# Products inside four fields: three mixed couples per eight fields in place of four, a split table load and a shorter one-hot ring

## The chip, the cores and the metric

One core of one Trainium2 chip runs the whole kernel. The metric is the device time of one execution in microseconds; times are medians of several runs. The engines are TensorE (PE, matmuls; PEld its weight loads), VectorE (DVE), ScalarE (ACT), GpSimd (POOL) and SyncE (SP), which issues most transfers.

## The reference, cut to what matters

```python
e = jnp.stack([tbl_0[ids[:, 0]], ..., tbl_31[ids[:, 31]]], axis=1)   # (512, 32, 64)
row, col = np.triu_indices(32, k=1)                                  # 496 products
z = jnp.einsum('bni,oni,bno->bn', e[:, row], kernel, e[:, col])      # kernel (64, 496, 64)
h = jnp.concatenate([z, dense_ctx], axis=1)                          # (512, 512)
h = jnp.maximum(h @ W_top1 + b_top1, 0.0)
h = jnp.maximum(h @ W_top2 + b_top2, 0.0)
y = h @ W_top3
```

For a batch of 512, 32 fields are looked up in tables of 1,000 to 125,000 rows of 64 numbers. Each two fields have a 64 x 64 matrix and give one number per example, the product of one embedding, the matrix and the other. The 496 numbers and 16 dense ones go through three layers. All is float32.

## The kernel before, in words

**Layout.** Embeddings lie transposed in `e_pair`: 16 pairs of fields, a pair q holding one field in partitions 0 to 63 and one in 64 to 127, with the batch of 512 along the free dimension. A matmul takes one half of a pair as the moving operand (64 rows, 512 columns) and up to two field matrices side by side as weights (128 columns), so that one PSUM bank holds two products' inner vectors, 64 partitions each. Two such matmuls, one from an upper and one from a lower half, fill two banks and are a *couple*. VectorE multiplies the two banks (128 x 1024) with what they meet (L390) and writes to `prod`. TensorE then sums over partitions with a selector matrix (`sum_up`, L424): two couples are a *group*, four matmuls that each add two rows to one of four 32-row strips of `z_ps`. A strip has 32 rows, so 16 plain groups fill a *chunk*, which ScalarE copies to `z_sb` (`evacuate`, L327). There are four chunks.

**Kinds of couples** (L46 and on, `met` at L146). `PAIR`: both fields of pair q against both fields of an earlier pair p, four products. `INSIDE`: for two neighbouring pairs, the product inside each; each of its banks holds one product in 64 partitions and zeros in the rest. `QUAD`: for pairs 12 to 15, in halves of 32 dimensions; a bank meets four earlier fields at once from `e_quad`, which SP builds with eight small transfers for each four fields (`build_quad`, L266). Four quad couples are one group; GpSimd adds their second halves (`half`) to the first (L312) before TensorE sums them. Before the change there are 76 plain couples and 52 quad couples, 128 in 51 groups (38 plain, 13 quad).

**Order.** The lists at L63 to L141 fix it. `COUPLES` is the order of TensorE and VectorE. `TRANSPOSE_AFTER` says after which couple a pair's embeddings are made: pairs 0 to 3 before all couples, pairs 4 to 7 right before their first use, later ones three couples earlier. `BURST_AFTER` says after which couple groups are summed: two plain groups at a time (`BURST`), three couples after their last (`LAG`), quad groups one at a time. `t_ps` has three slots of two banks (`T_RING`), so a matmul waits for VectorE's product three couples before (L468). The last groups (`LAST_GROUPS`) are summed among the first layer's matmuls.

**Embeddings.** Six fields have tables of 1,000 rows; they are pairs 0 to 2 (`ONEHOT_AT`) and come by matmul. Their tables are loaded whole to 125 partitions of 8 rows each (L262). The ids are spread over 125 partitions by a matmul (L457), copied by ScalarE (L318) and compared with row numbers by VectorE (`make_onehot`, L348), two 125 x 512 tiles for each of 8 chunks of a pair, in a ring of 16 tiles (`OH_RING`) that lies in `e_quad`; TensorE multiplies table by one-hot (`look_up`, L411). The other 26 fields are gathered by GpSimd, 104 indirect transfers of 128 rows each (L303), issued in order of the pairs, eight for a pair, all ahead of GpSimd's first quad addition. TensorE transposes a gathered pair (`transpose`, L404) once all its eight have landed, and ScalarE copies it to `e_pair` (`embed`, L320).

**SP's queue.** In order: ids and constants, the six tables, then the product matrices in 16 groups of 8 couples (512 KB each, L287) into a ring of four (`K_RING`), with the quad copies and the layers' weights between.

**Start of TensorE's queue.** Two warming matmuls on zeros (L453, `WARM`), six that spread the ids (L457), a wait for the constants (L459), the lookups of pairs 0, 1 and 2, the transposition of pair 3, couple 0.

Of the kernel before, what the change touches and what calls it, by code (L numbers as in the profile page):

```python
# [11 lines left out]
P = 128  # L12
# [13 lines left out]
OH_RING = 2 * ROW_CHUNKS  # L26
WARM = 2
# [18 lines left out]
PAIR, INSIDE, QUAD = range(3)  # L46
# [9 lines left out]
def _group(couples, rows):  # L56
    global _rows
    GROUPS.append((len(COUPLES), rows == 4, _rows // CHUNK_ROWS, _rows % CHUNK_ROWS))
    COUPLES.extend(couples)
    _rows += rows  # L60


_plain = []  # L63
for _q in range(QUAD_FROM):
    _plain += [(_q, PAIR, _p, None) for _p in range(_q)] + [(_q, INSIDE, None, None)] * (_q % 2)
for _i in range(0, len(_plain), 2):
    _group(_plain[_i:_i + 2], 2)
for _q in range(QUAD_FROM, PAIRS, 2):
    _quads = [(_k, _n) for _k in (_q, _q + 1) for _n in range(_q // 2)]
    _rest = [(_q + 1, PAIR, _q, None), (_q + 1, INSIDE, None, None)]  # L70
    for _i in range(0, len(_quads), 2):
        _group([(_k, QUAD, _n, _half) for _half in range(2) for _k, _n in _quads[_i:_i + 2]], 4)
        if _rest and _rows % CHUNK_ROWS == CHUNK_ROWS - 2:
            _group(_rest, 2)
            _rest = []
    if _rest:
        _group(_rest, 2)
# [7 lines left out]
CHUNKS = _rows // CHUNK_ROWS  # L85
# [29 lines left out]
for _k in range(NC):  # L115
    _ready = _next
    while _ready < NG and ends(_ready) + (QUAD_LAG if GROUPS[_ready][1] else LAG) <= _k + 1:
        _ready += 1
    _ready = min([_ready] + [g for g in range(_next + 1, NG) if GROUPS[g][2] != GROUPS[_next][2]])
    if _ready - _next >= (1 if GROUPS[_next][1] else BURST) or _ready > _next and GROUPS[_ready - 1][3] + (  # L120
            4 if GROUPS[_ready - 1][1] else 2) == CHUNK_ROWS:
        BURST_AFTER[_k] = range(_next, _ready)
        _next = _ready
# [8 lines left out]
K_GROUPS = NC // K_GROUP  # L132
K_RING, K_EARLY = 4, 4
# [6 lines left out]
for _q in range(4, PAIRS):  # L140
    TRANSPOSE_AFTER.setdefault(FIRST_OF[_q] - 1 - (LEAD if _q >= LEAD_FROM else 0), []).append(_q)  # L141

# [3 lines left out]
def met(k, bank):  # L146

    q, kind, n, _ = COUPLES[k]
    if kind == QUAD:
        return 2 * q + bank, range(4 * n, 4 * n + 4)  # L150
    if kind == PAIR:
        return 2 * q + bank, (2 * n, 2 * n + 1)
    return (2 * q - 1, (2 * q - 2, None)) if bank == 0 else (2 * q, (None, 2 * q + 1))


def tower(nc, ids, ids_in_rows, id_spread, row_number, tables, kernel_t, consts, w1, wd, dense_t, b1, w2, b2, w3, y):
    ctx = ExitStack()
    with ctx:
# [15 lines left out]
        e_pair = sb("e_pair", [P, PAIRS, BATCH])  # L174
# [13 lines left out]
        e_quad = sb("e_quad", [P, OH_RING, BATCH])  # L188
        onehot = e_quad[0:TABLE_P]
# [46 lines left out]
        e_done = sem("e_done")  # L236
        quad_built = [sem(f"quad_built_{n}") for n in range(QUADS)]
# [11 lines left out]

        def wait_for_addition(engine, d):  # L250
            engine.wait_ge(added, 2 * (d + 1))

        @block.sync
        def _(sp):
# [6 lines left out]
            for j, f in enumerate(ONEHOT_FIELDS):  # L261
                sp.dma_start(table[:, j], tables[f].rearrange("(p k) e -> p k e", p=TABLE_P)).then_inc(  # L262
                    table_arrived[j // 2], 16)
                if j == 1:
                    sp.dma_start(const[:], consts).then_inc(const_arrived, 16)
# [11 lines left out]
            for g in range(K_GROUPS):  # L277
# [9 lines left out]
                sp.dma_start(k_sb[:, ring:ring + K_GROUP, :],  # L287
                             kernel_t[:, K_GROUP * g:K_GROUP * (g + 1), :]).then_inc(k_arrived[g], 16)
# [26 lines left out]
        def _(act):  # L315
            for j in range(ONEHOTS):
                act.wait_ge(ids_spread, j + 1)
                nc.scalar.copy(ids_sb[:, j, :], ids_ps[j][0:TABLE_P, :]).then_inc(ids_copied, 1)  # L318
# [29 lines left out]
        def _(dve):  # L348
# [20 lines left out]
            for k in range(NC):  # L369
# [33 lines left out]
        def _(pe):  # L403
            def transpose(q):  # L404
                g = GATHERED_AT.index(q)
                pe.wait_ge(rows_arrived[g], 2 * 16 * NB)
# [17 lines left out]
            def sum_up(g):  # L424

                first, quads, chunk, row = GROUPS[g]
                if quads:
                    select, width = selector4[:, SEL4_W - 32 - row:SEL4_W - row], 4
                else:
                    select, width = selector[:, SEL_W - 32 - row:SEL_W - row], 2  # L430
                for s in range(STRIPS):
# [3 lines left out]
                        start=(row == 0), stop=(row + width == CHUNK_ROWS))  # L435
# [23 lines left out]
            pe.wait_ge(const_arrived, 16)  # L459
            for k in range(-1, NC):  # L460
                if k >= 0:
# [7 lines left out]

                    if kind != INSIDE:  # L470
                        sides = ((upper, q), (lower, q))
                    else:
                        sides = ((lower, q - 1), (upper, q))
# [129 lines left out]
```

## Time and profile before

| | |
|---|---|
| median of 3 runs | 239.25 us (239.09 to 240.2) |
| the profiled execution | 239.14 us |
| its span, first to last instruction | 237.3 us |
| TensorE busy | 96% of the span |
| VectorE, GpSimd busy | 72% each |
| ScalarE busy | 8% |

The span is what the trace shows; the execution's own time has some 1.8 us around it. In the trace each float32 matmul is two records, and a transposition or a copy is one record of its line. "x16" beside `t_ps L475` is therefore eight matmuls, four couples; "x16" beside `z_ps L433` is eight matmuls, two groups. Two matmuls of a couple, and four of a group, use different parts of the array and run at the same time, so that a record's own duration is longer than its share of the stretch.

### The profile page before, as it was taken

The page shows a single profiled execution, that of the slowest core. Times are in us where ns is not written, and L with a number is a line of the kernel's source. Part 1 is how long each engine was busy: PE and PEld are TensorE (multiplying, and loading weights), DVE is VectorE, ACT ScalarE, POOL GpSimd, SP SyncE. Part 2 cuts the span into 40 slices and gives each one's busy share as a digit, 9 for nine tenths or more (in the row PEclk, how much of TensorE's full clock was granted, in tenths as well). Part 3 has the DMA queues.
Part 4 walks back from the last instruction along what each step waited for, and adds up shares of the span by engine and source line. Part 5 has one row for each costly group of instructions (what it writes and reads, how often), then busy time and mean ns, then how long its engine had stood idle before and what let it go on. Part 6 is the DMA issues. An engine that isn't in the chain of part 4 may idle for free.

```text
span 237.3 us, 2851 instructions
## 1 busy us (share of the span) xinstructions
PE 228.8 (96%) x1138; PEld 80.1 (34%) x1138; DVE 171.5 (72%) x182; ACT 18.7 (8%) x31; POOL 170.9 (72%) x134
## 2 busy tenths in 40 slices
PE   7699999889889999999999999999999999999996
PEld 3233332333333333333333333332333333333341
DVE  2799429668676787878878878999999989930111
ACT  2500010000000000000000100000000000000121
POOL 4898777777777777777777777899959989950000
PEclk9999999999999999999999999999999999999999
DMA  2794224524315343514298322322210000000000
GB/s 50 181 261 143 77 50 125 169 50 116 96 25 125 110 113 90 143 28 114 37 373 183 102 44 88 110 67 90 48 43 0 0 3 0 0 0 3 0 0 0
DMA packets 10566, 19.32 MB, mean 81 GB/s; under 512 B 3646, under 2 KB 3902, under 8 KB 10425
## 3 DMA queue, kind: packets, MB, share of 16 engines
q1 hardware_dynamic: 7224, 15.72, 22.6%
q0 software_dynamic: 3328, 3.41, 8.2%
q8 instruction: 9, 0.15, 0.3%
q14 instruction: 5, 0.03, 0.0%
HBM read 15.45 MB, written 0.00 MB: 65 GB/s over the span
## 4 chain that ended last, share of the span: by engine, by line
PE 88%; DVE 8%; issue 2%; ACT 2%; DVEq 0%
PE t_ps L475 44%; PE z_ps L433 19%; PE tr_ps L419 7%; PE t_ps L490 4%; DVE prod L390 4%; PE t_ps L518 3%; PE z_ps L419 3%; DVE half L390 3%; PE tr_ps L408 3%; PE tr_ps L490 2%; PE tr_ps L453 2%; DVE e_quad L357 1%; ACT e_pair L325 1%; PE z_ps L525 1%; ACT prod L318 0%
## 5 line engine op out<-in xcount | busy, mean ns | idle before, releaser
L303 POOL DMA_INDIRECT rows<-table,idx x104 | 110.1, 1059 | 33.8 <-issue 31.4
L475 PE MATMUL t_ps<-e_pair,k_sb 64*128 64x512 f32 x512 | 122.6, 608 | 2.9 <-ACT e_pair L325 2.7
L390 DVE TENSOR_TENSOR prod<-t_ps,e_pair 128x1024 f32<-128x1024 f32 x76 | 88.6, 1218 | 31.4 <-PE t_ps L475 30.3
L475 PEld LDWEIGHTS t_ps<-e_pair,k_sb 64*128 64x128 f32 x512 | 45.1, 186 | 73.1 <-issue 41.3
L312 POOL TENSOR_TENSOR prod<-prod,half 128x1024 f32<-128x1024 f32 x26 | 60.6, 2370 | 5.9 <-DVE half L390 5.8
L433 PE MATMUL z_ps<-prod,const 128*32 128x512 f32 x408 | 50.0, 599 | 0.0
L390 DVE TENSOR_TENSOR half<-t_ps,e_quad 128x1024 f32<-128x1024 f32 x26 | 30.8, 1218 | 2.7 <-PE t_ps L475 2.3
L390 DVE TENSOR_TENSOR prod<-t_ps,e_quad 128x1024 f32<-128x1024 f32 x26 | 30.5, 1216 | 0.4 <-PE t_ps L475 0.4
L433 PEld LDWEIGHTS z_ps<-prod,const 128*32 128x32 f32 x408 | 10.2, 109 | 34.7 <-issue 25.3
L357 DVE TENSOR_SCALAR e_quad<-prod,row_numbers 125x512 f32<-125x512 f32 x48 | 19.4, 485 | 3.3 <-ACT prod L318 3.3
L325 ACT COPY e_pair<-tr_ps 128x512 f32<-128x512 f32 x14 | 8.2, 586 | 123.1 <-PE tr_ps L408 107.0
L419 PE MATMUL tr_ps<-e_quad,half 125*64 125x512 f32 x64 | 15.7, 647 | 2.0 <-DVE e_quad L357 2.0
L396 DVE TENSOR_SCALAR rows<-t_ps,b_sb 128x512 f32<-128x512 f32 x2 | 1.5, 751 | 16.2 <-PE t_ps L490 16.2
L490 PE MATMUL t_ps<-z_sb,w_sb 128*128 128x512 f32 x24 | 10.9, 596 | 0.0
L419 PEld LDWEIGHTS tr_ps<-e_quad,half 125*64 125x64 f32 x64 | 4.8, 150 | 12.5 <-issue 6.9
L408 PEld LDWEIGHTS tr_ps<-const,rows 128*128 128x128 f32 x48 | 5.0, 141 | 9.1 <-issue 9.1
L408 PE MATMUL tr_ps<-const,rows 128*128 128x128 f32 x48 | 7.9, 287 | 0.0
L329 ACT COPY z_sb<-z_ps 128x512 f32<-128x512 f32 x4 | 2.3, 586 | 66.9 <-PE z_ps L433 66.9
L419 PE MATMUL z_ps<-e_quad,half 125*64 125x512 f32 x32 | 7.0, 592 | 0.0
L518 PE MATMUL t_ps<-rows,w_sb 128*128 128x512 f32 x16 | 7.0, 592 | 0.0
L490 PEld LDWEIGHTS t_ps<-z_sb,w_sb 128*128 128x128 f32 x24 | 4.5, 190 | 6.1 <-issue 6.1
L453 PE MATMUL tr_ps<-prod 128*128 128x512 f32 x4 | 3.8, 1101 | 1.5 <-DVE prod L360 1.5
(30 smaller groups left out, 33.3 us busy)
## 6 DMA issues: line engine op xcount, KB each, us to landing
k_sb<-kernel_t SPq DMA_DIRECT2D x16, 512.0 KB, 3.9
e_quad<-e_pair SPq DMA_DIRECT2D x56, 64.0 KB, 2.0
rows<-table,idx POOLq DMA_INDIRECT x104, 2.5
half<-table SPq DMA_DIRECT2D x6, 250.0 KB
w_sb<-w SPq DMA_DIRECT2D x1, 1024.0 KB
w_sb<-w SPq DMA_DIRECT2D x1, 512.0 KB
dense_sb<-dense_t SPq DMA_DIRECT2D x1, 256.0 KB
const<-consts SPq DMA_DIRECT2D x1, 125.0 KB, 6.7
```

The costliest lines, as they stand in the source:

```text
L303: nc.gpsimd.indirect_dma_start(out=rows[:, i // 2, t, EMBED * (i % 2):EMBED * (i % 2 + 1)], out_offset=None, in_=tables[f], in_offset=bass ...
L312: nc.gpsimd.tensor_tensor(to, to, of, ALU.add).then_inc(added, 1)
L325: nc.scalar.copy(e_pair[:, q, :], e_ps(q)).then_inc(e_done, 1)
L357: nc.vector.tensor_scalar(onehot[:, n % OH_RING, :], ids_sb[:, 2 * i + side, :], row_numbers[:, k:k + 1], None, ALU.is_equal).then_inc(one ...
L390: nc.vector.tensor_tensor(ring[:, home(k)].rearrange("p (n b) -> p n b", n=2), t_ps[:, k % T_RING], meets, ALU.mult).then_inc(prod_done, 1)
L408: last = nc.tensor.transpose(e_ps(q)[:, P * t:P * t + P], rows[:, g, t, :], identity)
L419: last = nc.tensor.matmul(e_ps(q)[half], table[:, 2 * i + side, k, :], onehot[:, n % OH_RING, :], start=(k == 0), stop=(k == ROW_CHUNKS - 1))
L433: last = nc.tensor.matmul(z_ps[32 * s:32 * s + 32, :], select, prod[:, slot, bank * BATCH:(bank + 1) * BATCH], start=(row == 0), stop=(row ...
L453: nc.tensor.matmul(tr_ps[:].rearrange("p t b -> p (t b)"), warm[:, 0:P], warm[:, 0:BATCH], start=True, stop=True)
L475: last = nc.tensor.matmul(t_ps[:, k % T_RING, bank, :], k_sb[side, k % (K_RING * K_GROUP), :], e_pair[side, pair, :], start=True, stop=True)
L490: return nc.tensor.matmul(h1_ps[m], w1_sb[:, c, cols], z_sb[:, c, :], start=start, stop=stop)
L518: last = nc.tensor.matmul(h2_ps[m], w2_sb[:, c, m * P:(m + 1) * P], h1_sb[:, c, :], start=(c == 0), stop=(c == HID1 // P - 1))
```

## The change: what it does

The six products inside each four fields (two neighbouring pairs) were one `INSIDE` couple and one `PAIR` couple, four banks. Now they fill three banks of two products each, so eight fields (an *octet*) need three `MIXED` couples. For that, two fields that don't lie in one pair must stand above each other in 128 partitions. ScalarE makes four such slots for each octet, in four new places of `e_pair` that every octet uses again (`mix`), with two copies of 64 x 512 each, right after it has made the second pair of each two. VectorE's product of a mixed couple reads two slots with a step between them, and waits for their copies (`mixed_done`). There are 124 couples in 49 groups (36 plain, 13 quad).

The order of the lists changes with it: the first couple is now one of pair 2, pairs 4 to 7 are made after couples 6, 10, 14 and 21 (before: 7, 11, 17 and 23), pairs 8 to 15 after 26, 34, 42, 53, 64, 76, 88 and 101 (before: 28, 36, 46, 56, 68, 80, 94 and 107). Summing bursts follow couples 6, 10, 14, 18, 22 and so on, every fourth to couple 70, then each quad group from couple 81. In three cases, couples 6, 10 and 14, the same couple is now followed by a transposition and by a burst. The last groups are two quad and two plain ones (before: two and one). ScalarE's evacuation of chunk 0, after couple 34, now stands behind `mix(9)`.

Besides: each table comes in two transfers, of 112 and 13 partitions, the first two tables' issued by ScalarE at its start; the one-hot ring has 6 tiles in place of 16; the ring of product matrices has 3 groups in place of 4, with three early loads gated on one-hots 1, 6 and 11; one warming matmul in place of two; TensorE waits for the constants at the first transposition and not before the lookups.

```diff
-OH_RING = 2 * ROW_CHUNKS
-WARM = 2
+TABLE_PARTS = (slice(0, 112), slice(112, TABLE_P))
+OH_RING = 6
+WARM = 1
...
-PAIR, INSIDE, QUAD = range(3)
+PAIR, MIXED, QUAD = range(3)
...
+def _mixed(q):
+    return [(q, MIXED, 0, None)] * (q % 4 == 2) + [(q, MIXED, 1, None), (q, MIXED, 2, None)] * (q % 4 == 3)
 _plain = []
 for _q in range(QUAD_FROM):
-    _plain += [(_q, PAIR, _p, None) for _p in range(_q)] + [(_q, INSIDE, None, None)] * (_q % 2)
+    _pairs = [(_q, PAIR, _p, None) for _p in range(_q - _q % 2)]
+    _plain += _pairs[:-1] + _mixed(_q) + _pairs[-1:]
...
-K_GROUPS = NC // K_GROUP
-K_RING, K_EARLY = 4, 4
+K_GROUPS = -(-NC // K_GROUP)
+K_RING, K_EARLY = 3, 3
...
+MIXED_BANKS = (((3, 0, (0, 1)), (0, PAIRS, (2, 1))),
+               ((2, PAIRS + 1, (1, 3)), (5, PAIRS + 2, (4, 7))),
+               ((6, 2, (4, 5)), (7, PAIRS + 3, (6, 4))))
+MIXED_SLOTS = 4
+MEETS_MIXED = [[next(k for k, c in enumerate(COUPLES) if c[1] == MIXED and c[0] // 4 == j and c[2] == m)
+                for m in (0, 1, 1, 2)] for j in range(PAIRS // 4)]
...
-        e_pair = sb("e_pair", [P, PAIRS, BATCH])
+        e_pair = sb("e_pair", [P, PAIRS + MIXED_SLOTS, BATCH])
...
-        e_quad = sb("e_quad", [P, OH_RING, BATCH])
-        onehot = e_quad[0:TABLE_P]
+        e_quad = sb("e_quad", [P, 2 * QUADS, BATCH])
+        onehot = e_quad[0:TABLE_P, 0:OH_RING]
...
+        def load_table(engine, j):
+            rows_of = tables[ONEHOT_FIELDS[j]].rearrange("(p k) e -> p k e", p=TABLE_P)
+            for part in TABLE_PARTS:
+                engine.dma_start(table[part, j], rows_of[part]).then_inc(table_arrived[j // 2], 16)
...
-            for j, f in enumerate(ONEHOT_FIELDS):
-                sp.dma_start(table[:, j], tables[f].rearrange("(p k) e -> p k e", p=TABLE_P)).then_inc(
-                    table_arrived[j // 2], 16)
-                if j == 1:
+            for j in range(2, ONEHOTS):
+                load_table(sp, j)
+                if j == 3:
                     sp.dma_start(const[:], consts).then_inc(const_arrived, 16)
...
         def _(act):
+            for j in range(2):
+                load_table(act, j)
...
+            def mix(q):
+                octet, second = divmod(q // 2, 2)
+                act.wait_ge(e_done, q + 1)
+                if second:
+                    halves = (((upper, q - 1), (lower, q)), ((upper, q), (upper, q - 1)))
+                else:
+                    halves = (((upper, q), (lower, q - 1)), ((lower, q - 1), (lower, q)))
+                for i, (above, below) in enumerate(halves):
+                    slot = 2 * second + i
+                    if octet:
+                        act.wait_ge(prod_done, MEETS_MIXED[octet - 1][slot] + 1)
+                    for to, (half_of, pair) in ((upper, above), (lower, below)):
+                        nc.scalar.copy(e_pair[to, PAIRS + slot, :], e_pair[half_of, pair, :]).then_inc(mixed_done, 1)
...
                     embed(q)
+                    if q % 2:
+                        mix(q)
...
                 else:
-                    meets = e_pair[:, q - 1:q + 1, :]
+                    slots = slots_met(k)
+                    dve.wait_ge(mixed_done, 2 * (MIXED_SLOTS * (q // 4) + slots[1] - PAIRS + 1))
+                    meets = e_pair[:, slots[0]:slots[1] + 1:slots[1] - slots[0], :]
...
                 g = GATHERED_AT.index(q)
+                if g == 0:
+                    pe.wait_ge(const_arrived, 16)
...
-                pe.wait_ge(table_arrived[i], 2 * 16)
+                pe.wait_ge(table_arrived[i], 4 * 16)
...
-            pe.wait_ge(const_arrived, 16)
             for k in range(-1, NC):
```

## Rows read from the trace of the kernel before

**Rows 1.** The page, part 1: busy us (share of the span), instructions.

```profile
PE 228.8 (96%) x1138; PEld 80.1 (34%) x1138; DVE 171.5 (72%) x182; ACT 18.7 (8%) x31; POOL 170.9 (72%) x134
```

**Rows 2.** The chain of waits: start us, us, engine tile line xcount.

```profile
81.72 3.63 PE t_ps L475 x16
85.35 1.85 PE z_ps L433 x16
...
180.74 1.00 PE z_ps L433 x8
...
213.64 2.71 PE z_ps L433 x24
```

**Rows 3.** The same chain: first couples, first burst, transposition of pair 8.

```profile
33.03 3.63 PE t_ps L475 x16
...
40.01 1.85 PE z_ps L433 x16
...
77.35 0.59 PE tr_ps L408 x4
```

**Rows 4.** TensorE's waits: for what, us in total, times, longest us.

```profile
PE t_ps L475 <- ACT e_pair L325: 2.7, 4, 0.7
```

**Rows 5.** Timeline of the start: start us, us, engine line op, tiles.

```profile
1.45 3.78 PE L453 MATMUL tr_ps<-prod 128*128 128x512 f32 x4 [1.45 <-DVE prod L360]
...
3.34 0.54 DVE L364 CAST spread<-prod 6x750 fp32r<-6x750 f32 x1
...
5.17 2.92 PE L457 MATMUL t_ps<-ids_float,spread 6*125 6x512 f32 x6
...
7.17 19.38 DVE L357 TENSOR_SCALAR e_quad<-prod,row_numbers 125x512 f32<-125x512 f32 x48 [3.29 <-ACT prod L318]
...
10.05 0.29 PEld L419 LDWEIGHTS tr_ps<-e_quad,half 125*64 125x64 f32 x4 [2.69 <-DMA const<-consts]
```

**Rows 6.** Timeline of GpSimd's queue alone.

```profile
2.87 1.14 POOL L303 DMA_INDIRECT rows<-table,idx  x1 [2.43 <-DMA idx<-ids]
...
8.08 1.28 POOL L303 DMA_INDIRECT rows<-table,idx  x1 [0.30 <-issue]
9.66 11.97 POOL L303 DMA_INDIRECT rows<-table,idx  x1 [0.30 <-issue]
21.93 1.28 POOL L303 DMA_INDIRECT rows<-table,idx  x1 [0.30 <-issue]
23.52 1.00 POOL L303 DMA_INDIRECT rows<-table,idx  x1 [0.30 <-issue]
...
73.52 0.94 POOL L303 DMA_INDIRECT rows<-table,idx  x1 [0.30 <-issue]
...
143.42 0.94 POOL L303 DMA_INDIRECT rows<-table,idx  x1 [0.30 <-issue]
```

**Rows 7.** The page, part 6: DMA issues, KB each, us to landing.

```profile
k_sb<-kernel_t SPq DMA_DIRECT2D x16, 512.0 KB, 3.9
...
rows<-table,idx POOLq DMA_INDIRECT x104, 2.5
```

**Rows 8.** The page, part 5: ScalarE's embedding copies.

```profile
L325 ACT COPY e_pair<-tr_ps 128x512 f32<-128x512 f32 x14 | 8.2, 586 | 123.1 <-PE tr_ps L408 107.0
```

**Rows 9.** The chain again: lookups of pairs 0 and 1, pair 3.

```profile
10.05 8.65 PE tr_ps L419 x32
18.71 6.87 PE z_ps L419 x32
...
32.44 0.59 PE z_ps L408 x4
```

**Rows 10.** Windows: busy us (x) of each engine; PEclk, DMA share, GB/s.

```profile
14.00:18.00 4.00, 4.00 (x20) 1.26 (x18) 4.00 (x11) 0.00 (x0) 4.00 (x1) 1.00 1.03 259
...
19.00:20.50 1.50, 1.50 (x10) 0.53 (x8) 1.50 (x5) 0.34 (x1) 1.50 (x1) 1.00 0.33 120
```

**Rows 11.** Timeline of GpSimd: a run of the quad sums.

```profile
150.85 23.44 POOL L312 TENSOR_TENSOR prod<-prod,half 128x1024 f32<-128x1024 f32 x10 [0.80 <-DVE half L390]
```

More of the change, by code:

```diff
@@ L57, in _group @@
     global _rows
+    if _rows % CHUNK_ROWS + rows > CHUNK_ROWS:
+        _rows += -_rows % CHUNK_ROWS
     GROUPS.append((len(COUPLES), rows == 4, _rows // CHUNK_ROWS, _rows % CHUNK_ROWS))
@@ L60, in _group @@
     _rows += rows
+def _mixed(q):
+    return [(q, MIXED, 0, None)] * (q % 4 == 2) + [(q, MIXED, 1, None), (q, MIXED, 2, None)] * (q % 4 == 3)
 _plain = []
 for _q in range(QUAD_FROM):
-    _plain += [(_q, PAIR, _p, None) for _p in range(_q)] + [(_q, INSIDE, None, None)] * (_q % 2)
+    _pairs = [(_q, PAIR, _p, None) for _p in range(_q - _q % 2)]
+    _plain += _pairs[:-1] + _mixed(_q) + _pairs[-1:]
+for _q in range(QUAD_FROM, PAIRS, 2):
+    while len(_plain) > 1:
+        _group(_plain[:2], 2)
+        _plain = _plain[2:]
+    _quads = [(_k, _n) for _k in (_q, _q + 1) for _n in range(_q // 2)]
+    for _i in range(0, len(_quads), 2):
+        _group([(_k, QUAD, _n, _half) for _half in range(2) for _k, _n in _quads[_i:_i + 2]], 4)
+    _plain += _mixed(_q) + _mixed(_q + 1)
 for _i in range(0, len(_plain), 2):
     _group(_plain[_i:_i + 2], 2)
[L68 to L77, printed above, removed]
 NC = len(COUPLES)
@@ L84 @@
 STRIPS = 4
-CHUNKS = _rows // CHUNK_ROWS
+CHUNKS = -(-_rows // CHUNK_ROWS)
 SEL_W, SEL4_W = 62, 60
@@ L119 @@
     _ready = min([_ready] + [g for g in range(_next + 1, NG) if GROUPS[g][2] != GROUPS[_next][2]])
-    if _ready - _next >= (1 if GROUPS[_next][1] else BURST) or _ready > _next and GROUPS[_ready - 1][3] + (
-            4 if GROUPS[_ready - 1][1] else 2) == CHUNK_ROWS:
+    if _ready - _next >= (1 if GROUPS[_next][1] else BURST) or _ready > _next and _ready < NG and (
+            GROUPS[_ready][2] != GROUPS[_next][2]):
         BURST_AFTER[_k] = range(_next, _ready)
@@ L152, in met, with slots_met @@
         return 2 * q + bank, (2 * n, 2 * n + 1)
-    return (2 * q - 1, (2 * q - 2, None)) if bank == 0 else (2 * q, (None, 2 * q + 1))
+    moving, _, fields = MIXED_BANKS[n][bank]
+    return 8 * (q // 4) + moving, [8 * (q // 4) + f for f in fields]
+def slots_met(k):
+    q, _, m, _ = COUPLES[k]
+    return [slot if slot >= PAIRS else 4 * (q // 4) + slot for _, slot, _ in MIXED_BANKS[m]]
 def tower(nc, ids, ids_in_rows, id_spread, row_number, tables, kernel_t, consts, w1, wd, dense_t, b1, w2, b2, w3, y):
@@ L236, in tower @@
         e_done = sem("e_done")
+        mixed_done = sem("mixed_done")
         quad_built = [sem(f"quad_built_{n}") for n in range(QUADS)]
@@ L286, in _ @@
                 ring = K_GROUP * (g % K_RING)
-                sp.dma_start(k_sb[:, ring:ring + K_GROUP, :],
-                             kernel_t[:, K_GROUP * g:K_GROUP * (g + 1), :]).then_inc(k_arrived[g], 16)
+                sp.dma_start(k_sb[:, ring:ring + min(K_GROUP, NC - K_GROUP * g), :],
+                             kernel_t[:, K_GROUP * g:min(K_GROUP * (g + 1), NC), :]).then_inc(k_arrived[g], 16)
                 if g == WEIGHTS_AT:
@@ L427, in sum_up @@
                 if quads:
-                    select, width = selector4[:, SEL4_W - 32 - row:SEL4_W - row], 4
+                    select = selector4[:, SEL4_W - 32 - row:SEL4_W - row]
                 else:
-                    select, width = selector[:, SEL_W - 32 - row:SEL_W - row], 2
+                    select = selector[:, SEL_W - 32 - row:SEL_W - row]
                 for s in range(STRIPS):
@@ L434, in sum_up @@
                         z_ps[32 * s:32 * s + 32, :], select, prod[:, slot, bank * BATCH:(bank + 1) * BATCH],
-                        start=(row == 0), stop=(row + width == CHUNK_ROWS))
+                        start=(row == 0), stop=(g + 1 == NG or GROUPS[g + 1][2] != chunk))
                 last.then_inc(summed, 1)
@@ L468, in _ @@
                         pe.wait_ge(prod_done, k - T_RING + 1)
-                    if kind != INSIDE:
+                    if kind != MIXED:
                         sides = ((upper, q), (lower, q))
                     else:
-                        sides = ((lower, q - 1), (upper, q))
+                        sides = [((upper, lower)[met(k, bank)[0] % 2], met(k, bank)[0] // 2) for bank in range(2)]
                     for bank, (side, pair) in enumerate(sides):
@@ L554 @@
             for i, other in enumerate(places):
-                if other is None:
-                    continue
                 later, earlier = FIELD_AT[place], FIELD_AT[other]
```

## The prediction

> **What bounds the kernel now.** I read the page first: TensorE is busy 228.8 us of a 237.3 us span [rows 1], every other engine at most 72%. The chain of waits says the same in order of time: from 33 us to the end it is nearly all matmuls, four couples in 3.63 us (0.907 each) with two summing groups in 1.85 us (0.925 each) behind them, and in the quad part one group in 1.00 us [rows 2]. A couple or a group taken out of such a stretch is therefore worth its whole time. Three places are not TensorE at its pace. Seven couples stand ahead of the first summing burst and take 6.98 us (33.03 to 40.01) in place of 6.35, as VectorE's products come slower [rows 3]. Four times TensorE waits for a ScalarE copy of a fresh pair, 2.7 us in all [rows 4]. And the lookups start at 10.05 us, though the first one-hot tile is written at 7.17; what the weight load waited for last is the constants' transfer [rows 5].
>
> A second chain runs close behind: GpSimd's queue. It issues 104 gathers, one each 1.25 us (73.52 to 143.42 is 56 gathers), and only then the quad sums. The sixth took 11.97 us, and all later ones are about 12 us late [rows 6]: the 48th, the last that pair 8's transposition needs, would be issued at 2.87 + 47 x 1.25 = 61.6 without that and is issued at 73.52. It lands 2.5 us later [rows 7], at 76.0, and TensorE transposes pair 8 at 77.35 [rows 3]. So there is 1.3 us of room today. Whatever makes TensorE faster than that before pair 8 is lost unless the gathers come earlier too.
>
> **The change, part by part.** The sum is made against the profiled execution, 239.14 us (span 237.3), which is the median of the runs, 239.25, within 0.05%.
>
> *Fewer products.* 128 couples become 124, 51 groups 49: four octets of fields, each with two half-empty inside couples and two plain ones turned into three mixed ones. 4 x 0.907 = 3.63 us and 2 x 0.925 = 1.85 us of TensorE's own path [rows 2]. The quad part keeps its 13 groups and its stretch of 11 couples with no summing between. I gain nothing there.
>
> *Mixed slots.* 32 ScalarE copies of half height are new. ScalarE has no such row; bounds are nothing and its 586 ns copy [rows 8], and I take 0.59, as the free size is the same. That is 19 us on an engine that is busy 18.7 [rows 1]. The four for pair 1 (2.4 us) lie beside the third lookup (6.87 us [rows 9]). The four for pair 3 end some 3.6 us after the lookups, and VectorE wants the last of them for the sixth couple, 6.1 us after. Later ones are made six couples or more ahead. Their wait for an earlier octet's products holds up the next embedding copy and the evacuation of z, but is always for a couple at least five places back. Once an evacuation stands behind four of them (couple 34): it ends some 1.7 us after that burst, and TensorE wants the bank after four more couples, 3.63 us. So nothing; without that cover it would be those 1.7 us, once. VectorE's product with two slots apart has the shape of the old inside product: no difference.
>
> *Order of the transpositions.* Pairs 4, 5 and 6 are now transposed just ahead of a burst, which hides ScalarE's copy; pair 7 is not. Three of the four waits go: 3 x 0.67 = 2.0 us [rows 4]. Couple 0 now needs pair 2, copied 0.1 us after TensorE could start: +0.1.
>
> *Start.* One warming matmul in place of two ends near 3.4 us instead of 5.2; then the ids' spreading waits for the cast that ends at 3.34 + 0.54 = 3.9 [rows 5]. Two tables are now issued by ScalarE beside the ids' transfers. I give them 0.4 us of delay (bounds: nothing, and the 1.3 us by which 5.17 lies behind 3.9, when nothing is gained). So spreading starts near 4.3 instead of 5.17, the one-hots near 6.3 instead of 7.17, and the first two are there 0.81 later, near 7.1. With the wait for the constants moved to the first transposition, the lookups start then, at 7.15, 2.9 us ahead of 10.05, if tables 0 and 1 have landed: 512 KB at the 259 GB/s of [rows 10] are 2 us from about 1 us on, so by 4 to 5. The first lookup takes 8.65 us, the next 6.87 [rows 9]. I keep these 1.78 us of slower matmuls at the start; they can vanish or double.
>
> *Ring of three chunks.* VectorE makes a chunk of two tiles in 0.81 us (19.38 / 24 [rows 5]), TensorE uses one in 0.86 (6.87 / 8). Three chunks are enough to hide a hand-over. With gathers beside it VectorE has no room left: +0.3 us (0 to 1.3).
>
> *Tables in two transfers.* Between 19.0 and 20.5 us, tables and weights still pending, the DMA engines are 0.33 busy, 5.3 of 16; at 14 to 18 all are [rows 10]. So a 125-row table sits on a few engines. The Trainium skill, DMA: Bandwidth & Descriptors, section "Why a DMA increments its semaphore by 16 and not by 1", says that the number of engines is the largest divisor of the row count up to 16: 5 for 125, 16 for 112, 13 for 13. The trace agrees (5.3). With all engines and a ring of three weight groups instead of four, the 1.5 MB of tables and 1.5 MB of weights take some 12 us at 259 GB/s, done near 14 us. The queues have more issues (12 instead of 6), none on the path. Loads of weights now come 16 couples ahead of use, over 15 us, against 3.9 us to landing [rows 7]; the first stands behind 16 quad copies in SP's queue and still has over 10 us of room.
>
> *Gathers.* By the sums above TensorE ends the lookups near 29.85 (32.44 less 2.6) and then wants pair 8 at 68.0: 6.98 for the first seven couples, then transpositions at 0.6, bursts at 1.85, couples at 0.907 and one copy wait. Without a hold the 48th gather lands at 3.2 + 47 x 1.25 + 2.5 = 64.4. The room is 3.6 us, and it is the least: pairs 6, 7 and 9 have 5 us or more. The price is what of the hold remains over 3.6 us. Beside VectorE's one-hots two gathers took 1.58 and 1.59 us to the next in place of 1.25 (8.08 to 9.66, 21.93 to 23.52 [rows 6]); some 17 gathers at half of that extra are 2.9 us, at all of it 5.8. Why the sixth was held decides. It ran normally from about 20.35 on (its busy time less 1.28), when the tables were just ending; VectorE's one-hots went on to 26.55, and the gathers at 8.08 and 21.93 ran beside them. So I take the tables' backlog as the cause and no hold in the new kernel: 0 us (bounds 0 and 15.6, below). GpSimd then ends its gathers near 136 instead of 144.4, some 3 us after the first quad product can be there; its 26 sums of 2.344 us [rows 11] end near 197, and the last burst, at 213.64 today [rows 2], begins near 203.
>
> Sum: -2.9 + 0.3 - 3.63 - 1.85 - 2.0 + 0.1 = -10.0, so **229.2 us**.
>
> **Rivals.** *Part of the hold stays* (6 to 10 us): TensorE waits at pairs 5 to 8 for rows, the excess over 3.6: 231.6 to 235.6. For it: the shared DMA engines are still full until 14 us. *The whole hold stays*, 12 us: 48th gather at 76.3, 8.3 us behind 68.0: 237.5. The gains would then be almost gone.
>
> *The hold lasts as long as the one-hots* (the other side). VectorE now writes them until about 28.6 us, a chunk and a half before the lookups end, as its ring ties it to TensorE. If the sixth gather only gets through then, the 48th lands at 28.6 + 42 x 1.25 + 2.5 = 83.6, and TensorE stands 15.6 us in front of pairs 4 to 8: 244.8, slower. It turns to slower than before once the gathers' hold exceeds some 13.5 us. For it: the hold began under the one-hots. Against it: it ended 5 us before them, three gathers at least ran beside them [rows 6], and the small ring gives VectorE pauses. The Trainium skill, SBUF — State Buffer, section "Who interferes with whom", has a rule of this kind: a VectorE operation in a two-port mode and GpSimd exclude each other, whoever comes first for the whole instruction, and descriptor generation starves. By that rule the time would be 244.8 if VectorE leaves no gap; the trace bears it out by half, with one gather held 11.97 us and others that ran through.
>
> *The start is not earlier* (the change doesn't do what it says there): ids or tables land late, or the slow matmuls last longer; the lookups end as before: 232.1. For it: two more streams share the DMA engines in the first 5 us.
>
> **How the numbers follow.** Forecast 0.60, its own range 227.4 (no slow first lookup) to 231.4 (slow gathers beside the one-hots, +2.2). Part of the hold 0.17, start not earlier 0.11, whole hold 0.06, hold through the one-hots 0.06. A range of 227.4 to 235.0 leaves out the last two and the upper end of the second. About 0.5% (1.2 us) is what a measurement of this kernel can tell from no change: faster is all but the last rival and part of the whole-hold case, 0.90; same 0.04; slower 0.06.
>
> **What would show it.** Right: TensorE's lookups start near 7, no gather over 3 us, pair 8 transposed near 68, the waits of the couples for ScalarE's copies down to one, 124 couples at 0.907, one-hots ending near 28. Wrong: a wait of the transpositions for rows; a gather of 10 us or more; lookups over 7.2 us each after the first; VectorE waiting for mixed slots; quad groups summed later than 5 us after their products.

## The result, and the profile after

The changed kernel takes 229.0 us, the median of four executions (228.09 to 229.37), beside 239.53 (239.09 to 240.2) for the kernel before: a ratio of 0.955, 95% interval 0.952 to 0.959. The forecast was 229.2. An execution more than 1.5% above the fastest of its kernel counts as slow and enters no ratio below. The profiled execution has a span of 227.2 us in place of 237.3, 10.1 us less.

Line numbers move with the edit: the couples' matmuls are L529 (before L475), summing L489 (L433), lookups L475 (L419), transpositions L464 (L408), ScalarE's embedding copies L359 (L325), gathers L335 (L303). From the page after: the engines (part 1), the gathers and the new half-height copies (part 5), and the gathers' median time to landing (part 6).

```profile
PE 220.8 (97%) x1104; PEld 78.5 (35%) x1104; DVE 167.8 (74%) x178; ACT 38.4 (17%) x63; POOL 161.5 (71%) x134
...
L335 POOL DMA_INDIRECT rows<-table,idx x104 | 100.7, 968 | 34.7 <-issue 31.4
...
L374 ACT COPY e_pair<-e_pair 64x512 f32<-64x512 f32 x32 | 19.7, 617 | 0.8
...
rows<-table,idx POOLq DMA_INDIRECT x104, 2.8
```

TensorE is still the bound, 97% busy. ScalarE has the 32 new copies, 617 ns each, and has doubled its work to 17% of the span; that costs nothing, as none of the waits in the trace is for a mixed slot. The chain of waits of the kernel after, in order of time (start us, us, engine tile line xcount):

```profile
1.61 2.83 DMA prod<-id_spread
...
4.46 0.74 DVE spread L415
...
5.25 2.92 PE t_ps L513 x6
...
8.29 9.15 PE tr_ps L475 x32
17.44 6.87 PE z_ps L475 x32
24.31 6.88 PE tr_ps L475 x32
...
31.21 0.59 ACT e_pair L359
...
31.85 4.79 PE t_ps L529 x20
...
38.90 0.59 PE tr_ps L464 x4
39.48 1.85 PE z_ps L489 x16
...
69.64 0.59 PE tr_ps L464 x4
...
123.43 1.92 PE t_ps L529 x8
125.35 0.59 PE tr_ps L464 x4
125.93 1.92 PE t_ps L529 x8
...
202.60 3.57 PE z_ps L489 x32
```

Against [rows 2, 3, 9]: the lookups of pair 0 start at 8.29 in place of 10.05, but take 9.15 in place of 8.65; those of pairs 1 and 2 take 6.87 and 6.88 as before. They end at 31.19 in place of 32.44. A run of four couples is 3.63 us and two groups are 1.85 us, as before, and pair 8 is transposed at 69.64 in place of 77.35. At 38.90 a transposition is followed at once by a burst: this is one of the three that now hide ScalarE's copy. The last burst has 32 records, four groups, in place of 24. What TensorE waits for (us in total, times, longest):

```profile
PE t_ps L513 <- DVE spread L415: 1.7, 1, 1.7
...
PE t_ps L529 <- ACT e_pair L359: 0.7, 1, 0.7
```

Of the four copy waits of [rows 4] one is left, 0.7 us. GpSimd's queue:

```profile
3.76 1.09 POOL L335 DMA_INDIRECT rows<-table,idx  x1 [3.32 <-DMA idx<-ids]
...
23.22 1.28 POOL L335 DMA_INDIRECT rows<-table,idx  x1 [0.30 <-issue]
...
64.94 0.94 POOL L335 DMA_INDIRECT rows<-table,idx  x1 [0.31 <-issue]
...
134.85 0.94 POOL L335 DMA_INDIRECT rows<-table,idx  x1 [0.30 <-issue]
```

No gather takes over 1.28 us; the 11.97 us of [rows 6] are gone. The 48th gather is issued at 64.94 in place of 73.52, lands some 2.5 to 2.8 us later, near 67.6, and TensorE wants it at 69.6: 2 us of room. The last is issued at 134.85 in place of 143.42.

### The profile page after: what moved, and what is told of

It reads as the page before. It is cut to its first block, busy times and chain, and to the rows that moved or that the text cites. A ratio compares the mean times of both kernels' runs of the same rounds, so it can differ in the third digit from the quotient of the medians.

```text
span 227.2 us, 2835 instructions
## 1 busy us (share of the span) xinstructions
PE 220.8 (97%) x1104; PEld 78.5 (35%) x1104; DVE 167.8 (74%) x178; ACT 38.4 (17%) x63; POOL 161.5 (71%) x134
## 4 chain that ended last, share of the span: by engine, by line
PE 96%; DMA 1%; ACT 1%; SPq 0%; DVE 0%; issue 0%
PE t_ps L529 51%; PE z_ps L489 20%; PE tr_ps L475 7%; PE t_ps L544 5%; PE tr_ps L464 3%; PE t_ps L572 3%; PE z_ps L475 3%; PE tr_ps L544 2%; PE t_ps L513 1%; DMA prod<-id_spread 1%; PE z_ps L579 1%; ACT e_pair L359 1%; PE tr_ps L548 0%; DVE spread L415 0%; ACT rows L396 0%
## 5 line engine op out<-in xcount | busy, mean ns | idle before, releaser
L335 POOL DMA_INDIRECT rows<-table,idx x104 | 100.7, 968 | 34.7 <-issue 31.4
L529 PE MATMUL t_ps<-e_pair,k_sb 64*128 64x512 f32 x496 | 117.3, 606 | 0.9 <-ACT e_pair L359 0.7
L444 DVE TENSOR_TENSOR prod<-t_ps,e_pair 128x1024 f32<-128x1024 f32 x72 | 83.4, 1217 | 23.8 <-PE t_ps L529 23.6
L529 PEld LDWEIGHTS t_ps<-e_pair,k_sb 64*128 64x128 f32 x496 | 43.8, 186 | 70.9 <-issue 39.7
L489 PE MATMUL z_ps<-prod,const 128*32 128x512 f32 x392 | 48.1, 599 | 0.0
L359 ACT COPY e_pair<-tr_ps 128x512 f32<-128x512 f32 x14 | 8.2, 587 | 124.6 <-PE tr_ps L464 112.5
L408 DVE TENSOR_SCALAR e_quad<-prod,row_numbers 125x512 f32<-125x512 f32 x48 | 20.8, 497 | 3.6 <-ACT prod L352 2.1
L489 PEld LDWEIGHTS z_ps<-prod,const 128*32 128x32 f32 x392 | 9.8, 109 | 29.8 <-issue 23.3
L374 ACT COPY e_pair<-e_pair 64x512 f32<-64x512 f32 x32 | 19.7, 617 | 0.8
L475 PE MATMUL tr_ps<-e_quad,half 125*64 125x512 f32 x64 | 16.2, 664 | 0.1
L475 PEld LDWEIGHTS tr_ps<-e_quad,half 125*64 125x64 f32 x64 | 5.4, 153 | 10.5 <-issue 5.8
L464 PEld LDWEIGHTS tr_ps<-const,rows 128*128 128x128 f32 x48 | 5.0, 140 | 9.1 <-issue 9.1
L464 PE MATMUL tr_ps<-const,rows 128*128 128x128 f32 x48 | 7.9, 286 | 0.0
L475 PE MATMUL z_ps<-e_quad,half 125*64 125x512 f32 x32 | 7.0, 592 | 0.0
```

Source lines behind the costliest of these rows:

```text
L335: nc.gpsimd.indirect_dma_start(out=rows[:, i // 2, t, EMBED * (i % 2):EMBED * (i % 2 + 1)], out_offset=None, in_=tables[f], in_offset=bass ...
L359: nc.scalar.copy(e_pair[:, q, :], e_ps(q)).then_inc(e_done, 1)
L374: nc.scalar.copy(e_pair[to, PAIRS + slot, :], e_pair[half_of, pair, :]).then_inc(mixed_done, 1)
L408: nc.vector.tensor_scalar(onehot[:, n % OH_RING, :], ids_sb[:, 2 * i + side, :], row_numbers[:, k:k + 1], None, ALU.is_equal).then_inc(one ...
L444: nc.vector.tensor_tensor(ring[:, home(k)].rearrange("p (n b) -> p n b", n=2), t_ps[:, k % T_RING], meets, ALU.mult).then_inc(prod_done, 1)
L464: last = nc.tensor.transpose(e_ps(q)[:, P * t:P * t + P], rows[:, g, t, :], identity)
```

## The experiments

Two questions were open. The total came out as forecast, but the start had gained 1.25 us and not 2.6, so something else had given 1.4 us more. And the forecast rested on the tables' backlog as the cause of the held gather, with VectorE's train of one-hots as the rival.

### The held gather: ring and tables, one at a time

Ring of 14 tiles in the changed kernel:

```diff
-OH_RING = 6
+OH_RING = 14
```

> The changed kernel with a one-hot ring of 14 tiles in place of 6, tables still in two transfers. Two theories of why the sixth gather took 11.97 us in the kernel before. Tables' backlog (a 125-row table on few DMA engines): nothing is held here, no gather over 2 us, the 48th issued near 65 us as in the changed kernel, time 229 (228.3 to 229.7). VectorE's unbroken row of one-hots: with 14 tiles VectorE runs ahead without a pause, so a gather is held 8 us or more, the 48th lands near 76 in place of 67.5, TensorE waits for pairs 5 to 8 some 6 to 7 us, time 235 to 236.

Its four executions lie at 229.49, 241.1, 241.52 and 242.73 us; the traced one is the first. In its trace GpSimd's queue reads:

```profile
9.35 1.28 POOL L335 DMA_INDIRECT rows<-table,idx  x1 [0.30 <-issue]
10.94 1.28 POOL L335 DMA_INDIRECT rows<-table,idx  x1 [0.30 <-issue]
...
23.61 1.28 POOL L335 DMA_INDIRECT rows<-table,idx  x1 [0.30 <-issue]
```

From 7.77 to 23.61 us each gather starts 1.58 us after the one before and takes 1.28: four times 0.396, the time from one one-hot to the next (VectorE's one-hots run from 6.86 to 25.95 us without a pause). The gathers are tied to VectorE's rhythm but not held. The rhythm alone has a price: the lookups end at 30.3 in place of 31.2, but the 48th gather is issued at 66.69 in place of 64.94, and TensorE waits once for rows, 1.4 us. The times of this kernel spread over 13 us, those of the changed kernel over 1.3; neither theory had said that, and no trace shows an execution near 241.

Tables in one transfer, ring of 6 kept:

```diff
-TABLE_PARTS = (slice(0, 112), slice(112, TABLE_P))
+TABLE_PARTS = (slice(0, TABLE_P),)
...
-                pe.wait_ge(table_arrived[i], 4 * 16)
+                pe.wait_ge(table_arrived[i], 2 * 16)
```

> The changed kernel with each table in one transfer of 125 partitions again, ring of 6 tiles kept. Tables' backlog: a gather is held some 10 us, the DMA share falls to about 0.33 while the last tables come in, TensorE waits for rows, time 235 to 236. VectorE's row of one-hots: the ring of 6 makes pauses, no gather over 2 us, time 229 to 230, a little more only if the first two tables land after 8.3 us and the lookups start later.

231.49 us (230.43 to 231.99), ratio 0.965 (0.962 to 0.969). The backlog is back (from 20.5 to 21.5 us 0.32 of the DMA engines are busy), but nothing is held; the longest gather takes 1.30 us:

```profile
29.66 1.30 POOL L335 DMA_INDIRECT rows<-table,idx  x1 [0.31 <-issue]
```

So the backlog alone does not hold a gather. What the whole tables cost is the start: the small transfer that the spreading of the ids needs lands at 6.61 us in place of 4.44, and TensorE waits 3.9 us for it and its cast in place of 1.7:

```profile
PE t_ps L513 <- DVE spread L415: 3.9, 1, 3.9
```

Both undone:

> The changed kernel with both undone: ring of 14 tiles and tables in one transfer. Both theories: a gather is held 8 to 12 us as in the kernel before, 235 to 236. If the ring alone and the tables alone each hold nothing but this one does, both are needed at once. If even this one holds nothing, the cause is neither: 229.

Four executions from 230.92 to 243.25, median 237.63; the traced one (240.81) has the hold, and beside it TensorE's three waits for rows, 7.5 us:

```profile
10.15 1.28 POOL L335 DMA_INDIRECT rows<-table,idx  x1 [0.30 <-issue]
11.74 11.97 POOL L335 DMA_INDIRECT rows<-table,idx  x1 [0.30 <-issue]
```

```profile
PE tr_ps L464 <- DMA rows<-table,idx: 7.5, 3, 2.9
```

The sixth gather's 11.97 us of the kernel before are there again to the hundredth, and both holds begin 2.49 us after VectorE's first one-hot (11.74 less 9.25 here, 9.66 less 7.17 before). In both, the one-hots go on for 4.9 us after the hold. The backlog does not end with the holds. The backlog shows as a busy share of 0.30 or more of the DMA engines, five of 16; in the kernel before it goes on to about 26 us, 4.4 past the end of the hold at 21.63, and here it falls at 22, 1.7 ahead of the end at 23.71 (windows of the kernel before, then of this run; the last two numbers are DMA share and GB/s):

```profile
25.00:26.00 1.00, 1.00 (x8) 0.40 (x6) 1.00 (x3) 0.38 (x1) 0.79 (x1) 1.00 0.46 154
...
21.00:22.00 1.00, 1.00 (x8) 0.41 (x6) 1.00 (x4) 0.00 (x0) 1.00 (x1) 1.00 0.31 127
22.00:23.00 1.00, 1.00 (x8) 0.37 (x6) 1.00 (x4) 0.00 (x0) 1.00 (x1) 1.00 0.02 8
```

So the start and the length of the hold go with VectorE's one-hots, and its end not with that of the backlog. But the place in the train alone does not make one: in the trace of the ring of 14 with split tables a gather starts at the same place (9.35 less 6.86, also 2.49) and takes 1.28 us.

To take the two apart in the kernel before, its ring alone was made 6 tiles:

```diff
-OH_RING = 2 * ROW_CHUNKS
+OH_RING = 6
...
-        e_quad = sb("e_quad", [P, OH_RING, BATCH])
-        onehot = e_quad[0:TABLE_P]
+        e_quad = sb("e_quad", [P, 2 * QUADS, BATCH])
+        onehot = e_quad[0:TABLE_P, 0:OH_RING]
```

> The kernel before with a one-hot ring of 6 tiles and nothing else of the change. After the runs so far the theory is: a gather's issue and VectorE's one-hots exclude each other, and only an unbroken train of one-hots can hold a gather for long. Then: no gather over 3 us, the 48th issued near 62 to 64 us in place of 73.5, and the time not better than before by more than 0.5 us, as the old products did not wait for gathers: 239.0 to 240.5. Rival, the tables' backlog, which is untouched here: a gather held 8 to 12 us.

239.49 us (238.82 to 240.61, ten executions), ratio 1.000 (0.998 to 1.003). No gather takes over 1.28 us and the 48th is issued at 63.96 in place of 73.52, with the tables as they were:

```profile
24.69 1.28 POOL L303 DMA_INDIRECT rows<-table,idx  x1 [0.30 <-issue]
...
63.96 0.94 POOL L303 DMA_INDIRECT rows<-table,idx  x1 [0.30 <-issue]
```

The short ring alone ends the hold, and alone it is worth nothing, as the old products did not wait for the gathers.

Then its tables alone were split:

```diff
-                sp.dma_start(table[:, j], tables[f].rearrange("(p k) e -> p k e", p=TABLE_P)).then_inc(
-                    table_arrived[j // 2], 16)
+                rows_of = tables[f].rearrange("(p k) e -> p k e", p=TABLE_P)
+                for part in TABLE_PARTS:
+                    sp.dma_start(table[part, j], rows_of[part]).then_inc(table_arrived[j // 2], 16)
...
-                pe.wait_ge(table_arrived[i], 2 * 16)
+                pe.wait_ge(table_arrived[i], 4 * 16)
```

> The kernel before with the tables in two transfers and nothing else of the change. Train theory: the ring of 16 lets VectorE run unbroken until 26 us, a gather is held 8 us or more although the tables end near 10 us. Backlog theory: no gather over 2 us. The time is 239 to 240 either way, as long as the hold is not over some 13 us.

Four executions at 237.37, 238.15, 243.13 and 244.38, beside 239.55 for the kernel before in the same set: split tables without the short ring make the kernel's time uncertain. The traced one, at 237.37, is faster, which neither theory had forecast. The constants, queued behind the first two tables, hold up the lookups less: these start at 8.15 in place of 10.05 and end at 30.67 in place of 32.44. So the split alone, with two warming matmuls and the constants' wait kept, brings 1.8 us at the start:

```profile
8.15 8.78 PE tr_ps L421 x32
...
23.80 6.87 PE tr_ps L421 x32
```

Its gathers are tied to VectorE's rhythm, and one takes 3.65 us:

```profile
22.68 3.65 POOL L305 DMA_INDIRECT rows<-table,idx  x1 [0.30 <-issue]
```

It ends at 26.33, 0.1 us after the last one-hot (26.21). It is shorter than the 8 us of the one theory and longer than the 2 us of the other, so this run decides between neither; no trace shows the executions at 243 and 244.

The ring of 14 once more:

> The kernel of the ring of 14 tiles once more, for a trace of an execution near 241 us (three of its four executions were at 241 to 243, the traced one at 229.5 had all gathers within 1.28 us). Train theory: in the slow ones a gather is held 12 us or more though the tables have landed by 10 us, and TensorE's transpositions wait for rows some 10 us in all. Rival: the gathers run through there too, and the 12 us are elsewhere.

This one execution came out at 229.28, with all gathers within 1.28 us and one wait for rows of 1.0 us. That a held gather makes those 241 to 243 us is argued from the trace above with whole tables (240.81, hold and 7.5 us of waits), not shown for the split ones.

Last, the ring of 14 with a one-element write by VectorE behind every one-hot:

```diff
+        pause = sb("pause", [P, 2 * ROW_CHUNKS * len(ONEHOT_AT)])
...
                                                 row_numbers[:, k:k + 1], None, ALU.is_equal).then_inc(onehot_done, 1)
+                    nc.vector.memset(pause[:, n:n + 1], 0.0)
```

> The ring of 14 tiles with a one-element write by VectorE to a spare column behind every one-hot, so that the train is broken although VectorE never waits for the ring (the extra writes are work that the result doesn't need). Train theory: every execution is at 229 to 231, no gather over 3 us. Rival, the length of VectorE's run ahead and not its unbroken rhythm is what holds: some executions at 235 to 243 again.

229.2 us, four executions from 228.9 to 229.46, ratio 0.955 (0.952 to 0.958). VectorE runs ahead as in the ring of 14 without the write, and no gather takes over 1.30 us:

```profile
14.23 1.30 POOL L336 DMA_INDIRECT rows<-table,idx  x1 [0.30 <-issue]
15.84 1.30 POOL L336 DMA_INDIRECT rows<-table,idx  x1 [0.30 <-issue]
```

One to the next is 1.605 us, again four one-hots, which are now 0.401 apart. With the tables as in the changed kernel and VectorE as far ahead as with the ring of 14, these four executions lie within 0.6 us. That fits the unbroken rhythm as the cause of the spread and not the length of the run ahead, and does not show it: the one execution without the write in this set, on the same chip, came out at 229.28 too, and the four that spread over 13 us ran on another.

### The products alone, and everything else alone

The mixed products with the old start: whole tables on SP's queue, two warming matmuls, the constants' wait ahead of the lookups, ring of 14.

```diff
-            for j in range(2):
-                load_table(act, j)
...
-            for j in range(2, ONEHOTS):
+            for j in range(ONEHOTS):
                 load_table(sp, j)
-                if j == 3:
+                if j == 1:
...
-WARM = 1
+WARM = 2
```

> The mixed products alone: start, tables, constants' wait and two warming matmuls as in the kernel before, ring of 14 tiles (the memory has no room for 16 beside the four new slots). Theory: the products are worth 8.9 us on TensorE, but the 48th gather lands at 76 as before and TensorE wants pair 8 at 70.9 (32.4 + 0.7 + 37.8), so 5.1 us go to a wait for rows: 229.0 + 1.25 + 5.1 = 235.4 (234.5 to 236.5). Rival, the gathers do not matter: 230.3.

230.51 us (229.98 to 230.57), ratio 0.961 (0.959 to 0.964). The expected 235.4 is missed, because the hold was not there; the seventh gather takes longest:

```profile
11.33 2.47 POOL L335 DMA_INDIRECT rows<-table,idx  x1 [0.30 <-issue]
```

It is held to 13.80. VectorE writes 18 one-hots before its first pause, 0.25 us long at 14.47, when the ring is full; as the held gather was through by then, the pause did not free it, and what did is not shown. So the products and their order are worth 8.9 us (239.38 - 230.51) once the gathers come. Here they came with a ring of 14 and whole tables; with the same ring and tables and the new start, above, they did not in the trace.

Everything but the mixed products, in the kernel before:

The edit is the diff of the change without the mixed couples, their slots and their order.

> The kernel before with everything of the change except the mixed products: tables in two transfers, the first two issued by ScalarE, ring of 6 tiles, three product groups, one warming matmul, the constants' wait at the first transposition. By the changed kernel's trace the start is worth 32.44 - 31.19 = 1.25 us, so 239.4 - 1.25 = 238.1 (237.5 to 238.7), lookups ending near 31.2, no gather over 2 us. By the prediction's start term it would be 2.6 us, 236.8. If the earlier gathers had been worth anything to the old products, it would be below both.

237.67 us (236.68 to 238.2), ratio 0.990 (0.985 to 0.995), within the expectation. Its chain of waits:

```profile
7.92 9.83 PE tr_ps L428 x32
17.75 6.87 PE z_ps L428 x32
24.62 6.87 PE tr_ps L428 x32
...
207.32 2.77 PE tr_ps L498 x6
```

The lookups end at 31.49 in place of 32.44 [rows 9] and the couples at 207.32 in place of 208.30. The start is worth 1.0 us by the traces and 1.9 by the medians (239.57 - 237.67), and the products 8.7 (237.67 - 229.0): with the 8.9 above, the two parts add up.

### The start and the cuts

The two small transfers ahead of the gather indices:

```diff
-            sp.dma_start(idx[:], ids).then_inc(ids_arrived, 16)
             sp.dma_start(ids_row, ids_in_rows).then_inc(ids_row_arrived, 16)
             sp.dma_start(spread_raw, id_spread).then_inc(spread_arrived, 16)
+            sp.dma_start(idx[:], ids).then_inc(ids_arrived, 16)
```

> The changed kernel with the two small transfers that the ids' spreading needs issued ahead of the 52 KB of gather indices. Theory: the spreading starts at 5.25 because the 17.6 KB transfer lands at 4.44, third in the queue; issued 0.45 us earlier it lands near 3.9, the lookups start near 7.7 and the time falls by 0.5 to 0.7: 228.4 (228.0 to 228.8). The indices come 0.6 to 0.8 later, which the gathers can stand (2 us of room at pair 8). Rival: the two tables on ScalarE's queue delay these transfers whatever the order: 229.0, no change.

228.36 us (227.96 to 230.31): 0.6 us below the changed kernel, as expected, though the intervals of the two ratios overlap (0.950 to 0.958 beside 0.952 to 0.959). The lookups start at 7.50 in place of 8.29 and end at 30.55 in place of 31.19.

Transpositions of pairs 7, 11 and 12 moved:

```diff
-    TRANSPOSE_AFTER.setdefault(FIRST_OF[_q] - 1 - (LEAD if _q >= LEAD_FROM else 0), []).append(_q)
+    TRANSPOSE_AFTER.setdefault({7: 20, 11: 54, 12: 62}.get(_q, FIRST_OF[_q] - 1 - (LEAD if _q >= LEAD_FROM else 0)), []).append(_q)
```

> The changed kernel with the transpositions of pairs 7, 11 and 12 after couples 20, 54 and 62 in place of 21, 53 and 64. Theory: a run of couples that is cut by a transposition alone costs 0.11 to 0.15 us extra at each edge, and an exposed copy 0.74; pair 7 gets one couple of cover (gains about 0.6), pairs 11 and 12 stand ahead of a burst (0.15 and 0.2): 228.0 (227.7 to 228.4). Rival, the cuts cost nothing and only pair 7's copy counts: 228.4.

227.86 us (226.7 to 228.24), ratio 0.949 (0.945 to 0.953), 1.1 us below the changed kernel. All that TensorE waits for is now at the start, 1.5 and 1.2 us. From burst to burst, pair 7's stretch takes 4.43 us in place of 5.17, as the wait for its copy is gone; those of pairs 11 and 12 take 4.22 in place of 4.42, as each now has its four couples in one run. That is 0.74 and twice 0.20, 1.1 us in all. Pair 11's stretch:

```profile
105.50 3.63 PE t_ps L529 x16
109.14 0.59 PE tr_ps L464 x4
```

Both:

> The two edits before together. If they add up: 227.4 (227.0 to 228.0). If the gathers, with indices 0.7 us later, now stand in front of pair 7 or 8, some of it is lost: 228.0 and a wait of the transpositions for rows in the trace.

228.13 us (227.11 to 229.21): they do not add up, and no wait for rows is in the trace. The lookups start 0.66 us earlier than in the changed kernel and end 0.23 us later, as the first takes 10.04 us:

```profile
7.63 10.04 PE tr_ps L475 x32
```

Its first matmuls run at about half pace. In the 14 traces the first lookup takes 8.65 to 10.04 us, and its length does not follow its start: 8.65 from 10.05 on (the kernel before) and 8.68 from 7.89 (ring of 14), 9.98 from 10.49 (whole tables) and 10.04 from 7.63. So up to 1.4 us at the start comes and goes with the execution or the edit, for a reason that these runs do not show, and differences of a microsecond between executions may come from here.

## Why the prediction was right, and where it was not

Term by term, predicted and measured against the profiled execution:

| term | predicted | measured |
|---|---|---|
| lookups start | -2.9 | -1.76 (10.05 to 8.29) |
| first lookup | 0 | +0.50 (8.65 to 9.15) |
| ring of three chunks | +0.3 | 0 (6.87, 6.88) |
| couple 0 waits for pair 2 | +0.1 | +0.07 |
| four couples, two groups | -5.48 | -5.48 (3.63 and 1.85 unchanged) |
| three copy waits | -2.0 | -2.2 |
| runs of couples cut by a transposition | not seen | -0.96 |
| four couples in the quad part | 0 | -0.3 (4.02 to 3.70) |
| gathers | 0 | 0 |
| sum | -10.0 | -10.1 |

The quad part's stretch of 11 couples without bursts takes 11.4 us in both kernels; the 0.3 us are four couples behind it, which take 4.02 us in the timeline of the kernel before (from 162.03 on) where other such runs take 3.70. Why they did is not shown.

**The start was sized too large.** I gave the ids' transfers 0.4 us of delay from the two tables beside them, and 1.3 as the bound at which nothing is gained. It was the bound: the small transfer for the spreading lands at 4.44 us, its cast takes 0.74 us in place of 0.54, and the spreading starts at 5.25, against 5.17 before. What is left of the gain comes from the constants' wait, which no longer counts; the split alone would have done that, as the kernel before with split tables starts its lookups at 8.15. And the first lookup gave back half a microsecond.

**The cuts were not seen.** In the chain of before, nine runs of two couples take 1.92 us where 1.81 is their share of a run of four, and four single couples take 1.06 where it is 0.907; in the chain of after there are three and two, as at 123.43 and 125.93 above. That is 9 x 0.11 + 4 x 0.15 = 1.59 against 0.63, 0.96 us. A transposition ahead of a burst adds no cut. The prediction counted the copy's wait at these places and not the cut. The kernel with three more transpositions moved bears it out: two of them only joined a cut run, and each gave 0.2 us. So the start was overrated by 1.6 us, with its first lookup, and against that stand 1.0 for the cuts, 0.3 for the ring, 0.3 for the four couples and 0.2 for the copies. That the total came out within 0.2 us of the forecast is luck.

**The cause of the hold was wrong, its end right.** "I take the tables' backlog as the cause" failed: with whole tables and a ring of 6 no gather is held, in the changed kernel and in the old one. The reading behind it, that the sixth gather ran from about 20.35 us on, when the tables were just ending, does not hold either: the five busy DMA engines go on to about 26 us in that trace, and in the other one with the hold they stop 1.7 us before it ends. What ended the hold is the ring, which the prediction had only as a cost of 0.3 us; all seven traces with a ring of 6 have no gather over 1.30 us. That the forecast of no hold came true is luck as far as its reason goes, though one of its reasons against the rival was the right one: the short ring gives VectorE pauses (in the changed kernel it waits twice for TensorE after 9 us, 1.4 us in all, and its last 40 one-hots come 0.44 us apart).

The rival had named the engines: gathers and VectorE's one-hots do get in each other's way. The prediction held against it that gathers ran beside one-hots, and they do, at up to 0.34 us extra each (1.28 in place of 0.94). What stays open is whether a long hold also needs the backlog. Both traces with 11.97 us have a long ring and whole tables; one more with both, the products alone, has 2.47; the three with a long ring of plain one-hots and split tables have 1.28, 1.28 and 3.65.

The Trainium skill, SBUF — State Buffer, section "Who interferes with whom", says that when VectorE in a two-port mode meets GpSimd, the one that comes second blocks for the other's whole instruction. The gathers of 1.28 us fit that: their extra 0.34 us is less than one one-hot of 0.396. The rival went further, to the end of the one-hots and 15.6 us. The two holds of 11.97 us do not bear that out, as each ended 4.9 us before the last one-hot; the one of 3.65 us ended with it.

**The gathers' room.** It was 2.0 us. The forecast had 3.6 less 2.9 for gathers beside the one-hots, 0.7: that extra came out at 2.4 us (64.94 less 3.76 less 47 x 1.25), the first gather was issued at 3.76 and not at 3.2, and TensorE came to pair 8 at 69.6 and not at 68.0, as it had started later. With a hold the products lose part of their worth: in the traced execution with it TensorE waits 7.5 us for rows.

**Mixed slots** cost nothing, as forecast: 0.617 us a copy in place of 0.59, all under other work.

## What to carry to other kernels

Before the bound engine is made faster, list what it will want earlier and how much room each of these has today: here an off-path queue of gathers had 1.3 us, and with a shorter ring for another engine's tiles it was held in none of seven traces. Put an operation whose result another engine must copy right ahead of work that doesn't need it, and where it does not cut a run of like matmuls. An edit that is worth nothing alone (the short ring: ratio 1.000) can matter beside another one: the changed kernel with the longer ring took 229.5 to 242.7 us. So measure it both alone and with the rest before throwing it away.

## What the runs showed of the hardware that was not expected

A gather's issue takes 0.94 us alone. In an unbroken train of VectorE's float32 compare operations it takes mostly 1.28 us, or 1.28 plus a whole number of one-hots of 0.396 us: 2.47 (three), 3.65 (six), 11.97 (27, in two kernels). All three are multiples of three one-hots. This looks like a retry that must meet a gap, and a strict rhythm on both sides can miss it many times; the retry itself was not seen.

In 13 of the 14 traces the windows view shows the granted clock as 1.00 while the first lookup runs slowly; why is open. In the run with split tables and the old ring the same stretch reads 0.50, the 1.2 GHz level, after TensorE had been busy for 1.06 of 2 us (busy times as in [rows 10], then PEclk, DMA share, GB/s):

```profile
6.00:8.00 2.00, 1.06 (x5) 0.52 (x3) 0.88 (x3) 2.00 (x5) 1.70 (x2) 1.00 0.97 263
8.00:10.00 2.00, 1.85 (x8) 0.78 (x10) 2.00 (x7) 0.98 (x2) 1.40 (x2) 0.78 0.99 250
10.00:12.00 2.00, 2.00 (x7) 0.68 (x6) 2.00 (x6) 0.00 (x0) 1.68 (x2) 0.50 1.03 271
12.00:14.00 2.00, 2.00 (x10) 0.79 (x8) 2.00 (x6) 0.00 (x0) 1.70 (x2) 0.86 1.03 390
```

These means are 0.9, 2.0 and 0.6 us at half clock, 3.4 in all, which would cost 1.7 us by an estimate from these rows; the first lookup there takes 8.78 us, 1.9 over the next.
